# Filler matmuls at four places, first-block normalisation in pairs, and a moved bias step

## The edit

It changes the number and the places of fillers in the expert halves, adds fillers ahead of `wo` for blocks 1 to 6 and ahead of `up` for block 1, moves the wait for `o_attn_read` in `wo`, makes the first block's reciprocal roots in two pairs of tiles with the constant added by VectorE, and moves the bias preparation in `z_low` behind the low parts of the first block's activations.

```diff
--- before.py
+++ after.py
@@ -953,11 +953,11 @@
                 yield
                 keep_busy(1)
                 count(1, routes[1])
-                keep_busy(10)
+                keep_busy(7)
                 list_tokens(routes[1])
                 keep_busy(4)
                 list_rows(rows[1])
-            keep_busy(5)
+            keep_busy(3 if first else 11)
 
             def turn_in(a):
                 pe.wait_ge(gxn_ready, a + 1)
@@ -969,6 +969,10 @@
                     ins = T.transpose(bank[6 + a % 2][:, d * P:(d + 1) * P], xn[:, a % XB, d * P:(d + 1) * P],
                                       ident[:])
                 ins.then_inc(gtp_ready, 1)
+                if a == 0:
+                    keep_busy(5 if first else 3)
+                if a == 1:
+                    keep_busy(2)
 
             def up(e):
                 s = e % GE
@@ -1087,6 +1091,7 @@
         zr_in = [sem(f"zr_in{k}") for k in range(2)]
         xr_in = [sem(f"xr_in{k}") for k in range(2)]
         o_stored = sem("o_stored")
+        pair_var, pair_sum, pair_rstd = sem("pair_var"), sem("pair_sum"), sem("pair_rstd")
         zvar, zrstd, z_ready, zh_ready = sem("zvar"), sem("zrstd"), sem("z_ready"), sem("zh_ready")
         proj_ready = [sem(f"proj_ready{k}") for k in range(2)]
         proj_read = [sem(f"proj_read{k}") for k in range(2)]
@@ -1159,8 +1164,14 @@
                 ins.then_inc(done, 1)
 
             def z_stats(b, j):
-                pool.wait_ge(zvar, b.n + 1)
-                power(rsz, mvz, "eps_in", JT, zrstd, None if is_first(b) else shz)
+                if is_first(b):
+                    for h in range(2):
+                        c = slice(2 * h, 2 * h + 2)
+                        pool.wait_ge(pair_sum, h + 1)
+                        G.tensor_tensor(rsz[:, c], rsz[:, c], cst["minus_half"][:, 0:2], ALU.pow).then_inc(pair_rstd, 1)
+                    return
+                pool.wait_ge(zvar, b.n)
+                power(rsz, mvz, "eps_in", JT, zrstd, shz)
 
             def z_norm(b, j):
                 rows = z_mid[bass.ds(b.n * BT, BT), :].rearrange("(j p) d -> p j d", p=P)
@@ -1260,29 +1271,44 @@
                         own.step(ins)
                 ins.then_inc(done, 1)
 
+            def pair_eps(h):
+                v.wait_ge(pair_var, 2 * h + 2)
+                c = slice(2 * h, 2 * h + 2)
+                V.tensor_tensor(rsz[:, c], mvz[:, c, 1], cst["eps_in"][:, 0:2], ALU.add).then_inc(pair_sum, 1)
+
             def z_stats(b, j):
                 if is_first(b):
                     for t in range(JT):
                         v.wait_ge(z_tile[t], 16)
                         own.step(V.bn_stats(stz[:, t, :], zb[0][:, t, :]))
                         if t:
-                            own.after(own.n - (1 if t == 1 else 2))
-                            own.step(V.bn_aggr(mvz[:, t - 1, :], stz[:, t - 1, :]))
-                    own.after(own.n - 1)
-                    V.bn_aggr(mvz[:, JT - 1, :], stz[:, JT - 1, :]).then_inc(zvar, 1)
+                            own.after(own.n - 1)
+                            if t == JT - 1:
+                                pair_eps(0)
+                            V.bn_aggr(mvz[:, t - 1, :], stz[:, t - 1, :]).then_inc(pair_var, 1)
+                    own.after()
+                    V.bn_aggr(mvz[:, JT - 1, :], stz[:, JT - 1, :]).then_inc(pair_var, 1)
+                    pair_eps(1)
                     return
                 v.wait_ge(z_in[b.par], b.turn * 16 + 16)
-                wait(v, zrstd, b.n)
+                if b.n == 1:
+                    v.wait_ge(pair_rstd, 2)
+                else:
+                    wait(v, zrstd, b.n - 1)
                 stats(lambda t: zb[b.par][:, t, :], stz, mvz, JT, zvar)
 
             def z_norm(b, j):
                 if is_first(b):
-                    v.wait_ge(zrstd, 1)
                     for t in range(JT):
+                        v.wait_ge(pair_rstd, t // 2 + 1)
                         norm_rows(nc, zb[0][:, t, :], zb[0][:, t, :], mvz[:, t, 0:1], rsz[:, t:t + 1]).then_inc(z_ready, 1)
 
 
             def z_low(b, j):
+                for k in range(KD):
+                    v.wait_ge(zh_ready, b.n * KD + (k + 1))
+                    V.tensor_tensor(zt_l[:, k, :], proj[k][:], zt_h[:, k, :].bitcast(F32),
+                                    ALU.subtract).then_inc(proj_read[k], 1)
                 if is_first(b):
 
                     v.wait_ge(par_in, 16 * 6)
@@ -1293,10 +1319,6 @@
                     own.link(V.tensor_copy(b2_up[32:33, :], b2_raw[32:33, :]))
                     own.link(V.tensor_tensor(b2_hl[32:33, :], b2_raw[32:33, :], b2_up[32:33, :].bitcast(F32),
                                              ALU.subtract))
-                for k in range(KD):
-                    v.wait_ge(zh_ready, b.n * KD + (k + 1))
-                    V.tensor_tensor(zt_l[:, k, :], proj[k][:], zt_h[:, k, :].bitcast(F32),
-                                    ALU.subtract).then_inc(proj_read[k], 1)
 
             def fold(b, j):
                 h, i = divmod(j, 3)
@@ -1516,7 +1538,7 @@
             def z_norm(b, j):
                 if is_first(b):
                     return
-                act.wait_ge(zrstd, b.n + 1)
+                act.wait_ge(zrstd, b.n)
                 norm_rows_act(zb[b.par], zb[b.par], rsz, shz, JT, z_ready, True)
 
             def mix_norm(b, q):
@@ -1706,8 +1728,10 @@
                 if is_first(b) and q == 0:
                     hidden_bias()
                     keep_busy(18, o_attn)
+                wait(pe, o_attn_read, quarter_no)
+                if 0 < b.n < NB - 1 and q == 0:
+                    keep_busy(3 if b.n == 1 else 5, o_attn)
                 pe.wait_ge(yg_done, b.n * 2 + 2)
-                wait(pe, o_attn_read, quarter_no)
                 for t in range(QT):
                     c = slice((q * QT + t) * P, (q * QT + t + 1) * P)
                     for k in range(KD):
@@ -1727,6 +1751,9 @@
 
             def up(b, j):
                 q, m = divmod(j, KF // 2)
+                if b.n == 1 and j == 0:
+                    pe.wait_ge(gelu_done[0], b.n * 4)
+                    keep_busy(6, upb[0])
                 if m == 0:
                     pe.wait_ge(yt_ready, KD * (b.n * 2 + q + 1))
                 wait(pe, gelu_done[m % 2], b.n * 4 + (2 * q + m // 2))
```

## The computation

```python
x = x + 0.5 * ffn(layernorm(x))          # 8 experts, top 1, capacity 160, hidden 1024
z = layernorm(x)
q, k, v, a, g = z@Wq, z@Wk, z@Wv, z@Wa, z@Wg      # a complex: size -> sigmoid, phase kept
y = q * scan(a, k*v) * silu(g)           # h[t] = a[t]*h[t-1] + (k*v)[t]
y = ln1((y @ Wo).real + z)
x = x + ln2(gelu(y @ W1 + b1) @ W2 + b2 + y)
x = x + 0.5 * ffn(layernorm(x))          # same experts, routed anew
```

## Baseline

| what | value |
|---|---|
| device time, median of 3 (lowest to highest) | 702.91 us (702.84 to 703.67) |
| profiled execution: its own time, its span | 710.14 us, 708.4 us |
| TensorE matmul busy | 654.4 us, 92% of the span |
| TensorE weight load busy | 576.8 us, 81% |
| VectorE busy | 475.7 us, 67% |
| ScalarE busy | 450.6 us, 64% |
| GpSimd busy | 194.8 us, 28% |
| mean granted TensorE clock | 0.974 of full speed |

### Its profile

One profiled execution on the slowest core, in us unless ns is written; L12 is line 12 of the kernel. 1 busy time (PEld: TensorE's weight loads), 2 busy tenths in 40 slices (PEclk: granted clock), 3 DMA queues, 4 the chain that ended last, 5 costly groups with the idle time before them and its releaser, 6 DMA issues. The chain is left out here.

```text
span 708.4 us, 11935 instructions
## 1 busy us (share of the span) xinstructions
PE 654.4 (92%) x4510; PEld 576.8 (81%) x4523; DVE 475.7 (67%) x1042; ACT 450.6 (64%) x810; POOL 194.8 (28%) x290
## 2 busy tenths in 40 slices
PE   8889999989998999999999999999998999789993
PEld 7568999465678899798898898898887788589993
DVE  6844500447979989889989989988989876510001
ACT  4224442169699799798899798897797244244440
POOL 6160111220024126126216216215224231500112
PEclk9999999999999999999999999999999999899998
DMA  9979960612011011021022021011011095207700
GB/s 276 322 258 314 376 219 16 179 64 60 31 59 52 25 45 51 26 75 46 31 75 74 1 75 59 17 45 46 1 45 45 3 354 195 58 18 245 253 22 26
DMA packets 53010, 74.10 MB, mean 105 GB/s; under 512 B 4774, under 2 KB 44795, under 8 KB 52952
## 3 DMA queue, kind: packets, MB, share of 16 engines
q1 hardware_dynamic: 48600, 59.84, 26.1%
q0 software_dynamic: 4352, 13.49, 5.3%
HBM read 58.26 MB, written 15.20 MB: 104 GB/s over the span
## 5 line engine op out<-in xcount | busy, mean ns | idle before, releaser
L1639 PE MATMUL bank<-zt_h,w_in_h 128*128 128x512 f32 x192 | 80.0, 417 | 6.2 <-DVE qg L1313 3.5
L1639 PE MATMUL bank<-yt_h,w_h 128*128 128x256 f32 x256 | 74.3, 290 | 6.1 <-DVE yt_l L1423 4.0
L982 PE MATMUL bank<-xdt,ring 128*128 128x160 f32 x512 | 76.7, 309 | 1.2 <-ACT xdt L814 0.6
L1640 PE MATMUL bank<-zt_l,w_in_h 128*128 128x512 f32 x192 | 75.9, 395 | 0.0
L982 PEld LDWEIGHTS bank<-xdt,ring 128*128 128x128 f32 x512 | 73.9, 198 | 2.4 <-issue 2.0
L1641 PE MATMUL bank<-zt_h,w_in_l 128*128 128x512 f32 x192 | 75.5, 393 | 0.0
L787 DVE SCALAR_TENSOR_TENSOR xo<-bank,gate,xg 128x256 f32<-128x256 f32 x20 | 9.2, 481 | 96.9 <-PE bank L1009 96.9
L995 PE MATMUL bank<-hid,ring 128*128 128x160 f32 x512 | 72.8, 300 | 1.5 <-DVE idx_s L771 0.7
L1639 PE MATMUL bank<-w_h,ht_h 128*128 128x256 f32 x256 | 73.7, 288 | 0.0
L995 PEld LDWEIGHTS bank<-hid,ring 128*128 128x128 f32 x512 | 70.4, 190 | 2.3 <-issue 2.3
L1640 PE MATMUL bank<-yt_l,w_h 128*128 128x256 f32 x256 | 72.1, 282 | 0.0
(11 more groups left out here) (252 smaller groups left out, 1634.2 us busy)
## 6 DMA issues: line engine op xcount, KB each, us to landing
ring<-in_L_ffn_w SPq DMA_DIRECT2D x32, 1024.0 KB, 8.3
z_mid<-zb POOLq DMA_DIRECT2D x8, 512.0 KB, 3.4
zr<-z_mid SPq DMA_DIRECT2D x16, 256.0 KB, 2.9
xr<-x_mid SPq DMA_DIRECT2D x16, 256.0 KB, 3.8
out<-xq POOLq DMA_DIRECT2D x16, 256.0 KB, 4.3
zb<-x_mid SPq DMA_DIRECT2D x7, 512.0 KB, 4.9
xc<-in_L_attn_x SPq DMA_DIRECT2D x4, 512.0 KB, 4.7
ring<-in_L_attn_x SPq DMA_DIRECT2D x4, 512.0 KB, 7.7
```

The lines of the kernel that those rows point to most:

```text
L982: ins = T.matmul(bank[b][:, 0:CAP], w1_of(s)[:, k, m * P:(m + 1) * P], xdt[:, k, e * CAP:(e + 1) * CAP], start=k == 0, stop=k == KD - 1)
L1639: T.matmul(out, left[0], right[0], start=start, stop=False)
L1640: T.matmul(out, left[0], right[1], start=False, stop=False)
```

## A guess before measuring

TensorE, busy 92% of the span, bounds the kernel through its waits and clock falls. Terms 4.4 + 0.7 + 0.9 + 1.6 + 1.0 = 8.6 us, less 1.1 for reappearing falls: 702.9 - 7.5 = 695.4 us, range 692.3 to 699.5.

## Timing with the edit

The edit saved 0.69% of the run time.

| kernel | median us (lowest to highest, runs) | before beside it | ratio, 95% interval |
|---|---|---|---|
| changed kernel | 699.87 (698.11 to 700.03, 5) | 703.67 (702.84 to 707.90, 5) | 0.9931 (0.9901 to 0.9960) |
| the same once more, beside the kernel without the second half's fillers | 699.48 (696.29 to 701.04, 6) | 705.51 (700.98 to 707.41, 17) | 0.9912 (0.9880 to 0.9943) |

By the two ratios the change is 0.7 to 0.9% faster, 4.8 to 6.2 us; the medians themselves lie 3.8 and 6.0 us apart. The profiled execution took 699.87 us (span 698.2 us), against 710.14 us for the one of before. These two differ by 10.3 us, more than twice what the ratio of the timed runs gives: the profiled execution of before is slower than all of its timed ones.

A forecast was written before the change was run, and what follows sets the result against it.

The forecast's parts named there:

- `wo`: Attention stage: fillers ahead of these eight matmuls prevent three clock falls, 5.0 us less 0.6 for VectorE, giving 4.4 us.
- block 1's `up`: Waits 1.9 us, then runs 3.2 us at low clock; full pace worth 1.3 us, VectorE absorbs half: 0.7 us.
- the second half: Second expert half: token list released 0.9 us sooner, and 1.6 us from the first expert's `up`.
- the earlier token list: Second expert half: three fillers fewer, about 0.4 us each, release the list 0.9 us sooner, until VectorE limits it.
- the first expert's `up`: Second expert half: takes 6.36 us against 4.51 at full clock; fillers through the gather wait return 1.6 us.
- The slower end that the forecast described: Clock falls anyway, five fillers of 0.4 us each overrun six waits by up to 1 us each: 705 us; chance slower 0.03.
- The start of attention: Pairs and the moved bias step bring the first projection forward about 1.0 us, until the seven fillers ahead limit it.
- The first expert half: Filler changes in the first expert half: claimed to give nothing.

## Review

### Why the prediction had the side right and the sizes wrong

The forecast was 695.4 us from 702.9, a gain of 7.5 us (range 692.3 to 699.5); measured were 699.87 us beside 703.67 us, a gain of 4.8 us by the ratio 0.9931 (698.1 us, reckoned from the forecast's 702.9), and 6.2 us when the same kernel was run again beside before (699.48 us). The main cause of the gain is that fillers hold TensorE's clock at its upper level in two places: in the second expert half, where the changed kernel went from 699.48 to 703.55 us with that half's fillers alone put back as they were, and at `wo`, the matmuls on the gated scan's result in the attention stage, where it took 703.11 us with these fillers alone left out. Which of the two is worth more, the times do not settle.

The forecast's errors have opposite signs: too much at `wo` and at block 1's `up`, too little in the second half. That the sum lies no further off is in part luck.

**The second half, forecast at 2.5 us (0.9 for the earlier token list, 1.6 for the first expert's `up`).** Right in kind, too small: with this half's fillers put back the changed kernel took 4.1 us longer. While rows are gathered by DMA TensorE used to stand idle for about 1.8 and 0.7 us ahead of two pairs of transposes, and with the old fillers put back in the changed kernel the granted clock behind them was 0.50 from 606 to 610 us. With 11, 3 and 2 fillers in these waits it is 1.00 throughout. In three profiled executions without the fillers the first expert's `up` (its first product, 32 matmuls) took 7.29 to 7.38 us, and only in the one that the forecast was read from 6.36; with them it took 4.58 or 4.59 us. So that term is 2.7 to 2.8 us in most executions. From the routing's `count` to the end of the second expert's `up` the stretch is 3.2 to 3.4 us shorter (21.8 to 21.9 us against 25.0 to 25.2), and 5.2 us against the profiled execution of before, whose clock fell once more in the second expert's `up` (0.75 granted from 625 to 630 us). The token list itself came only about 0.4 us sooner against those three executions, and 0.8 us against the profiled execution of before. So most of this part is the clock and not the three fillers fewer ahead of the list; no run separates the two.

**`wo`, forecast at 4.4 us for three falls of the clock.** The mechanism held, the count did not. A fall of the clock behind `wo` costs about 1.7 us (the next `wo` comes 53.5 us later in place of 51.8), and fillers prevent it: 0 falls in 24 chances in four profiled executions with them. Without them 8 in 24, in four others: 3, 1, 1 and 3. Seven of the eight came behind the 12 waits of 1.6 to 1.7 us in blocks 2, 4 and 6, one behind the eight waits of 1.0 to 1.1 us in blocks 3 and 5, and none in block 1. The forecast took the three falls of one profiled execution as what every execution pays; on average it is two, 3.4 us. Taking only these fillers out of the changed kernel cost 3.2 to 3.6 us by the medians and 2.3 to 3.7 us by the ratios to before. Five fillers fit even the shorter wait of 1.04 us: the distance from one `wo` to the next stays 51.8 us, the same as without fillers where no fall came. The slower end that the forecast described, fillers at the low clock overrunning these waits, did not come: in the changed kernel the five took 1.24 us.

**Block 1's `up` (the first product of the MLP), forecast to give 0.7 us.** This step failed. The forecast read a wait of 1.9 us, and 3.2 us at the low clock behind it, as block 1's. They stand around 227 us and belong to the second quarter of block 0, where the change puts no filler; in both profiles of the changed kernel they are still there. This fall does not come every time either: over all eight profiled executions the clock fell behind this wait in five and stayed at 1.00 in three. This timeline of TensorE shows the wait in the changed kernel:

```profile
224.94 0.39 PE L1661 MATMUL bank<-yt_h,w_h 128*128 128x256 f32 x1 [1.91 <-DVE yt_l L1445]
```

Block 1's `up` begins at 254 us, where TensorE had no such wait. Here are first the changed kernel and then the kernel with only the experts' fillers moved:

```profile
252.27 1.89 PE L1738 MATMUL bank<-wo_f,yo 128*128 128x256 f32 x8
...
254.00 1.46 PE L1668 MATMUL bank<-iota_p,ones_h 128*128 128x512 bf16 x6
255.11 0.47 PE L1661 MATMUL bank<-yt_h,w_h 128*128 128x256 f32 x1
```

```profile
252.87 1.89 PE L1718 MATMUL bank<-wo_f,yo 128*128 128x256 f32 x8
...
254.54 0.39 PE L1643 MATMUL bank<-yt_h,w_h 128*128 128x256 f32 x1
```

From `wo` to `up` it is 2.84 us with the six fillers and 1.67 us without. Block 1 takes 52.9 to 53.1 us in all five profiled executions that have them and 51.7 us in the three that don't: they cost 1.2 us, and no later block is shorter for it. No run leaves these six out alone. Two falls saved (3.4 us) less this 1.2 us is 2.2 us, and the attention stage's fillers alone measured 2.5 us (0.6 to 4.3).

The three fillers ahead of block 1's first `wo` can cost time as well. The forecast counted six waits of 1.0 to 1.6 us ahead of `wo`; the execution that it was read from had five. With the clock fallen around 227 us it had none ahead of block 1's, and in the changed kernel the three fillers stand where TensorE had no wait to fill:

```profile
239.03 0.81 PE L1668 MATMUL bank<-iota_p,ones_h 128*128 128x512 bf16 x3
```

From the second `wo` of block 0 to the first of block 1 it is 41.0 to 41.1 us in the three executions with these fillers and that fall, and 40.4 us in the two with the fall alone. Without the fall there is a wait of about 1 us, and the distance is 39.9 to 40.0 us with and without them.

**The start of attention, forecast at 1.0 us.** At the first projection it is there: 6.4 to 6.6 us after the first statistics with pairs and moved bias step, 7.6 to 8.0 without. What reaches the end is open: this part alone gave a ratio of 0.9997 (0.9970 to 1.0023).

**The first expert half, forecast at nothing.** Not measured by itself. In the two profiles of the changed kernel TensorE waits 2.2 and 0.6 us there for an expert's weights to arrive by DMA, and it waited 1.7 us in one with the old fillers. In the profiled executions the attention stage's first statistics begin anywhere from 129.2 to 132.6 us, in no order with the change, so this half is a source of spread.

The parts do not add up cleanly. The experts' fillers alone gave 5.9 us (3.9 to 8.0) in four runs, more than the traces' 3.3 us and more than the 4.1 us that the second half's were worth inside the changed kernel. The intervals, some 2 us either way, leave room for this, and what of it is chance wasn't settled.

The page "TensorE: Matmul & The Clock Gate" of the Trainium skill, section "What's actually happening", says that the clock has just two levels, half and full, and that the same kernel may show another number of slow matmuls from run to run. The traces agree: stretches read 0.50 or 1.00, or in between where they hold both, and the same wait of 1.65 us led to a fall once in three times within one execution.

### What to carry to other kernels

Fill a wait of TensorE only where the trace shows the wait, and find out by block and quarter whose it is: the same source line served two blocks 30 us apart, and six fillers at the wrong one cost 1.2 us in each of the five profiled executions that had them. The number of falls of the clock differs from one profiled execution to the next, so count them over several before multiplying. Here fillers paid where waits came just before a dense stretch of matmuls: in two short waits ahead of 32 matmuls, and in the waits of 1.6 to 1.7 us ahead of `wo`. At about the length of the wait at the full clock they added nothing to the distance between two `wo`; where there was no wait, they cost about their own length.

### What the runs showed of the hardware that was not expected

- Equal waits do not lead to equal clocks: without fillers it fell behind 8 of 24 `wo`, whose waits were mostly 1.0 to 1.7 us: behind 7 of the 12 waits of 1.6 to 1.7 us, and once behind a wait of 1.12 us.
- The low clock lasts beyond the few matmuls that follow the wait: 32 matmuls at 4.5 us took up to 7.4 us.
- Two roots of 128x2 on GpSimd took 1.53 us together, where one of 128x4 had taken 1.04 us; VectorE's normalisation still began 0.3 us sooner after the first statistics, as it can begin with the first half.
- Before ranged over 5.9 us in 25 runs. Its mean granted clock ranged from 0.968 to 0.977, and the three slowest runs (707.79 to 708.22 us) are the three at 0.968.
